# Zero products on TensorE during the first loads, quartered key weights, a finer rotation on GpSimd, and stacking in three lots

**Profile.** How to read it: one execution, slowest core, us unless ns; L and a number is a source line. 1 busy time by engine, 2 the same in 40 slices (tenths; PEclk the granted TensorE clock), 3 DMA queues, 4 the chain that set the end, 5 groups by cost and what they waited for, 6 DMA issues and landing times.

```text
span 545.3 us, 9577 instructions; the slowest of 8 cores (533.4 to 545.3 us)
## 1 busy us (share of the span) xinstructions
PE 485.8 (89%) x3776; PEld 421.9 (77%) x3776; DVE 283.0 (52%) x666; ACT 216.1 (40%) x567; POOL 63.1 (12%) x49
## 2 busy tenths in 40 slices
PE   2989999979999997888899968988999999998596
PEld 2978777669999876666899866767999998776343
DVE  2747776267343468764712567744612223687322
ACT  3510474332122247872323146654111221586220
POOL 0310000032000048302400000003400000000000
PEclk9969999999999998998799977999999999999779
DMA  6640200693479960000249999200445999951720
GB/s 168 196 136 1 98 1 2 242 339 119 161 233 116 147 251 1 1 2 2 77 159 148 114 264 382 100 1 1 154 155 189 197 118 318 323 233 22 288 78 16
DMA packets 18184, 75.70 MB, mean 139 GB/s; under 512 B 3892, under 2 KB 11297, under 8 KB 12892
## 3 DMA queue, kind: packets, MB, share of 16 engines
q1 hardware_dynamic: 18140, 75.08, 50.5%
HBM read 66.00 MB, written 0.20 MB: 121 GB/s over the span
## 4 chain that ended last, share of the span: by engine, by line
PE 74%; DVE 8%; ACT 7%; DMA 6%; issue 3%; SPq 2%; DVEq 0%
PE ring L582 37%; PE wide L885 15%; PE ring L597 9%; DMA keys<-weights 5%; PE wide L720 4%; PE wide L739 2%; PE wide L746 2%; ACT weights L1104 2%; PE ring L687 2%; SPq L494 2%; PE ring L979 1%; DMA first_matrices<-in_wk 1%; DVE negmax L1379 1%; DVE queries_or_hidden L1387 1%; ACT scores_kept L1089 1%
## 5 line engine op out<-in xcount | busy, mean ns | idle before, releaser
L597 PE MATMUL ring<-ident,weights 100*121 100x100 f32 x384 | 67.5, 293 | 13.1 <-ACT weights L1104 11.6
L597 PEld LDWEIGHTS ring<-ident,weights 100*121 100x121 f32 x384 | 54.4, 196 | 22.5 <-ACT weights L1104 18.1
L582 PE MATMUL ring<-xnT,first_matrices 128*128 128x200 f32 x352 | 67.3, 353 | 1.5 <-ACT xnT L1051 0.9
L582 PEld LDWEIGHTS ring<-xnT,first_matrices 128*128 128x128 f32 x352 | 65.0, 204 | 2.2 <-ACT xnT L1051 1.4
L1379 DVE TENSOR_REDUCE negmax<-ring 100x1 f32<-100x361 f32 x96 | 49.5, 525 | 13.9 <-PE ring L582 13.6
L582 PE MATMUL ring<-xnT,expert_slots 128*128 128x200 f32 x320 | 56.1, 332 | 0.0
L1387 DVE COPY queries_or_hidden<-ring 121x300 f32<-121x300 f32 x104 | 47.6, 463 | 13.4 <-PE ring L597 12.8
L582 PEld LDWEIGHTS ring<-xnT,expert_slots 128*128 128x128 f32 x320 | 54.4, 190 | 0.0
L1674 DVE TENSOR_TENSOR queries_or_hidden<-query_parts_or_active,scores_kept 128x400 f32<-128x400 f32 x32 | 25.2, 793 | 52.9 <-ACT query_parts_or_active L1200 52.9
L1104 ACT ACTIVATE weights<-scores_kept,negmax 100x361 f32<-100x361 f32 x64 | 38.0, 594 | 28.9 <-DVE negmax L1376 28.9
L885 PE MATMUL wide<-queries_or_hidden,first_matrices 128*128 128x200 f32 x256 | 48.1, 346 | 0.9 <-DVE queries_or_hidden L1674 0.9
(11 more groups left out here) (230 smaller groups left out, 775.4 us busy)
## 6 DMA issues: line engine op xcount, KB each, us to landing
first_matrices<-in_experts SPq DMA_DIRECT2D x6, 2048.0 KB, 26.8
expert_slots<-in_experts SPq DMA_DIRECT2D x6, 2048.0 KB, 21.1
keys<-weights SPq DMA_DIRECT2D x48, 180.5 KB, 16.3
first_matrices<-in_experts SPq DMA_DIRECT2D x4, 1536.0 KB, 7.0
expert_slots<-in_experts SPq DMA_DIRECT2D x4, 1536.0 KB, 9.9
first_matrices<-in_experts SPq DMA_DIRECT2D x5, 1024.0 KB, 5.1
expert_slots<-in_experts SPq DMA_DIRECT2D x4, 1024.0 KB, 13.3
matrices<-in_matrices SPq DMA_DIRECT2D x3, 1280.0 KB, 16.8
```

Source lines behind the costliest of these rows:

```text
L582: op = pe.matmul(o, l, r, start=first, stop=last)
L597: op = pe.transpose(o, i, ident[0:rows, 0:rows])
```

**Starting point.**

| | before |
|---|---|
| time, median of 3 runs | 543.95 us (540.49 to 559.81) |
| the profiled execution's own time | 547.16 us |
| its span (slowest core, core 3) | 545.3 us |
| spans of cores 0 to 7 | 533.4, 535.4, 534.5, 545.3, 541.7, 536.0, 534.8, 535.9 us |
| granted clock of cores 0 to 7 | 0.961, 0.961, 0.965, 0.946, 0.952, 0.958, 0.961, 0.965 |
| busy: PE, PEld, DVE, ACT, POOL | 485.8, 421.9, 283.0, 216.1, 63.1 us |
| first product of the kernel, core 3 | 10.18 us |
| PE's wait for the stacked keys, whole kernel | 0.6 us, once |

**Computes.**

```python
# x: 16 x 100 x 256, ctx: 16 x 361 x 256, 16 heads
# first layer: 64 dimensions to a head
n = layernorm(x)
k, v = split(ctx @ Wkv)              # 256 -> 1024 keys, 1024 values
x = x + tanh(g0) * (softmax(masked(n @ Wq @ k.T * scale)) @ v @ Wout + bout)
# ... mixture of experts, second layer ...
# third layer: 16 dimensions to a head
kp = rope(ctx @ wk + bk)             # [x1*cos - x2*sin, x2*cos + x1*sin]
kp = kp * rsqrt(mean(kp**2) + eps) * kn_w
scores = rmsnorm(rope(layernorm(x) @ wq + bq)) @ kp.T * scale
```

**Patch.** There are four parts. (1) A tile of zeros is set by VectorE, and TensorE multiplies it with itself 17 times (bf16, 128 rows by 512 columns) into a PSUM bank that nothing has used yet, before it waits for the first operands. (2) The key weights come and are split in four quarters of 256 columns instead of two halves, in the order context 0, quarters 0 and 1, context 1, quarters 2 and 3. (3) GpSimd's first work, the split of the value weights, waits for the norm of x; the rotation, its sum, the squares and two of the sums of squares go tile by tile (6 tiles of 256 columns). (4) Of the third layer's stacking, 4 transfers are issued after the second expert, 4 after the third and 8 after the fourth.

```diff
...
 AHEAD = 3
 PAIRS_AHEAD = 4
 TURNED = 5
-BUSY_PHASE, BUSY_FIRST, BUSY_HEAD = 20, 16, 2
+BUSY_PHASE, BUSY_FIRST, BUSY_HEAD, BUSY_LOADING = 20, 16, 2, 17
 PARTS = 3
 WEIGHT_PARTS = 3
...
     M.active = parts[:, 0:4 * NT].rearrange("p (n t) -> p n t", n=2)
     M.mixedT = parts[:, 4 * NT:(4 + KD) * NT].rearrange("p (k t) -> p k t", k=KD)
     M.ident16 = sb("ident16", [128, 128], BF16)
+    M.still = sb("still", [128, 512], BF16)
     M.negmax = sb("negmax", [S, HEADS_ALL])
     M.total = sb("total", [S, HEADS_ALL])
     M.inv_k = sb("inv_k", [KP, NB * KT, HEADS])
...
     M.moments_ready = steps("moments_ready", norms)
     M.roots_ready = steps("roots_ready", norms)
     M.logs_ready = steps("logs_ready", norms[:5] + ["keys"] + norms[5:9] + ["queries0", "queries1"] + norms[9:])
-    M.ctx_split, M.wk_split = [{n: steps(f"{what}_{n}", range(2)) for n in ("high", "low")} for what in ("ctx", "wk")]
+    M.ctx_split, M.wk_split = [{n: steps(f"{what}_{n}", range(parts)) for n in ("high", "low")} for what, parts in (("ctx", 2), ("wk", 4))]
+    M.still_set = sem("still_set")
     M.wv_split = steps("wv_split", range(2))
     M.first_high = steps("first_high", [n for n in M.order if n.startswith(("k0", "q0"))])
     M.q_squared = sem("q_squared")
...
     M.answers_split = steps("answers_high", range(QUADS))
     M.scattered = sem("scattered")
     M.small_loaded = {n: sem(f"{n}_loaded") for n in M.small}
-    M.loaded = {n: sem(f"{n}_loaded") for n in ("ctx_0", "ctx_1", "x", "wk_0", "wk_1", "wq", "wv_0", "wv_1", "wo", "cos",
+    M.loaded = {n: sem(f"{n}_loaded") for n in ("ctx_0", "ctx_1", "x", "wk_0", "wk_1", "wk_2", "wk_3", "wq", "wv_0", "wv_1", "wo", "cos",
                                                 "sin", "matrices_1", "matrices_2", "matrices_3")}
     M.slot_loaded = [sem(f"slot{n}_loaded") for n in range(SLOTS)]
     M.late_loaded = {(half, e): sem(f"{half}_of_expert_{e}_loaded") for half, e in LATE}
...
         n = slot_number(L, e)
         sp.dma_start(M.slot[n][:, 0:expert_width(L)], A[f"experts{L}"][e]).then_inc(M.slot_loaded[n], 16)
-    def stack_keys():
-
-        for s in range(STACK):
+    def stack_keys(part, parts):
+
+        for s in range(part * STACK // parts, (part + 1) * STACK // parts):
             for m in range(KD):
                 sp.dma_start(M.kstack[16 * s:16 * s + 16, 8 * m:8 * m + 8, :], M.kparts[:, K_PART[s], m, :])\
                     .then_inc(M.k_stacked, 16)
...
                 sp.dma_start(dst, A[name].partition_broadcast(shape[0]) if same else A[name]).then_inc(M.small_loaded[name], 16)
     early = ("gates", "ident", "key_mask", "query_mask")
-    for n in range(2):
-        load(f"ctx_{n}", M.ctxT[:, :, n, :], A["ctxT"][:, :, n, :])
-        load(f"wk_{n}", M.w0["wk"][:, :, n * 512:(n + 1) * 512], A["wk0"][n])
+    for b in range(NB):
+        load(f"ctx_{b}", M.ctxT[:, :, b, :], A["ctxT"][:, :, b, :])
+        for n in (2 * b, 2 * b + 1):
+            load(f"wk_{n}", M.w0["wk"][:, :, n * 256:(n + 1) * 256], A["wk0"][n])
     load("x", M.x[:, :, :], A["x"].rearrange("b s d -> s b d"))
     load_small(early)
     for n in range(2):
...
             wait_used(sp, M, L, e)
             load_expert(*divmod(L * E + e + SLOTS, E))
+            if L == 1 and e in (1, 2):
+                sp.wait_ge(M.k_parts.sem, M.k_parts.at(str(L + 1)))
+                stack_keys(e - 1, 4)
             if e == 3:
                 sp.wait_ge(M.k_parts.sem, M.k_parts.at(str(L + 1)))
-                stack_keys()
+                for part in (0, 1) if L != 1 else (1,):
+                    stack_keys(part, 2)
             if (L, e) == (1, 3):
                 load("matrices_3", M.wset[1][:, :], A["matrices3"])
...
         for n in range(2):
             scatter(1, n)
+    pe.wait_ge(M.still_set, 1)
+    for _ in range(BUSY_LOADING):
+        pe.matmul(M.wide[:, 1, :], M.still[:, 0:128], M.still[:, :], start=True, stop=True)
     for half in range(2):
         for b in range(NB):
             pe.wait_ge(M.ctx_split["low"].sem, M.ctx_split["low"].at(b))
-            pe.wait_ge(M.wk_split["low"].sem, M.wk_split["low"].at(half))
             for m in range(4 * half, 4 * half + 4):
+                pe.wait_ge(M.wk_split["low"].sem, M.wk_split["low"].at(m // 2))
                 name, cols = f"k0.{m}.{b}", slice(m * 128, (m + 1) * 128)
                 split_products(name, bank(M, name)[:, 0:CE],
                                [(M.w_high["wk"][:, k, cols], M.w_low["wk"][:, k, cols], M.ctx_high[:, k, b, :], M.ctx_low[:, k, b, :])
...
                 name = f"k0.{m}.{b}"
                 first_high(name, M.kT0[:, m, b * CE:(b + 1) * CE], bank(M, name)[:, 0:CE])
-    for n in range(2):
-        act.wait_ge(M.loaded[f"ctx_{n}"], 16)
-        act.activation(M.ctx_high[:, :, n, :], M.ctxT[:, :, n, :], ACT.Copy)\
-            .then_inc(M.ctx_split["high"].sem, M.ctx_split["high"].one(n))
-        act.wait_ge(M.loaded[f"wk_{n}"], 16)
-        cols = slice(n * 512, (n + 1) * 512)
-        act.activation(M.w_high["wk"][:, :, cols], M.w0["wk"][:, :, cols], ACT.Copy)\
-            .then_inc(M.wk_split["high"].sem, M.wk_split["high"].one(n))
+    for b in range(NB):
+        act.wait_ge(M.loaded[f"ctx_{b}"], 16)
+        act.activation(M.ctx_high[:, :, b, :], M.ctxT[:, :, b, :], ACT.Copy)\
+            .then_inc(M.ctx_split["high"].sem, M.ctx_split["high"].one(b))
+        for n in (2 * b, 2 * b + 1):
+            act.wait_ge(M.loaded[f"wk_{n}"], 16)
+            cols = slice(n * 256, (n + 1) * 256)
+            act.activation(M.w_high["wk"][:, :, cols], M.w0["wk"][:, :, cols], ACT.Copy)\
+                .then_inc(M.wk_split["high"].sem, M.wk_split["high"].one(n))
     high_keys(0)
     act.wait_ge(M.small_loaded["gates"], 16)
     act.activation(M.tanh[:, :], M.small["gates"][:, :], ACT.Tanh).then_inc(M.tanh_done, 1)
...
     dve.memset(M.eps[:, 0:1], LN_EPS)
     dve.memset(M.eps[:, 1:2], 16 * RMS_EPS).then_inc(M.eps_set, 1)
+    dve.memset(M.still[:, :], 0.0).then_inc(M.still_set, 1)
     def low_keys(half):
...
                     .then_inc(done.sem, done.one(name))
-    for n in range(2):
-        dve.wait_ge(M.ctx_split["high"].sem, M.ctx_split["high"].at(n))
-        dve.tensor_tensor(M.ctx_low[:, :, n, :], M.ctxT[:, :, n, :], M.ctx_high[:, :, n, :].bitcast(F32), ALU.subtract)\
-            .then_inc(M.ctx_split["low"].sem, M.ctx_split["low"].one(n))
-        dve.wait_ge(M.wk_split["high"].sem, M.wk_split["high"].at(n))
-        cols = slice(n * 512, (n + 1) * 512)
-        dve.tensor_tensor(M.w_low["wk"][:, :, cols], M.w0["wk"][:, :, cols], M.w_high["wk"][:, :, cols].bitcast(F32), ALU.subtract)\
-            .then_inc(M.wk_split["low"].sem, M.wk_split["low"].one(n))
+    for b in range(NB):
+        dve.wait_ge(M.ctx_split["high"].sem, M.ctx_split["high"].at(b))
+        dve.tensor_tensor(M.ctx_low[:, :, b, :], M.ctxT[:, :, b, :], M.ctx_high[:, :, b, :].bitcast(F32), ALU.subtract)\
+            .then_inc(M.ctx_split["low"].sem, M.ctx_split["low"].one(b))
+        for n in (2 * b, 2 * b + 1):
+            dve.wait_ge(M.wk_split["high"].sem, M.wk_split["high"].at(n))
+            cols = slice(n * 256, (n + 1) * 256)
+            dve.tensor_tensor(M.w_low["wk"][:, :, cols], M.w0["wk"][:, :, cols], M.w_high["wk"][:, :, cols].bitcast(F32), ALU.subtract)\
+                .then_inc(M.wk_split["low"].sem, M.wk_split["low"].one(n))
     low_keys(0)
     dve.wait_ge(M.small_loaded["key_mask"], 16)
...
         pool.wait_ge(M.emptied["dve"].sem, M.emptied["dve"].at(f"kn2.{NB * KT // 2 - 1}"))
         pool.wait_ge(M.loaded["cos"], 16)
         pool.wait_ge(M.loaded["sin"], 16)
-        for b in range(NB):
-            t = slice(b * KT, (b + 1) * KT)
-            pool.tensor_tensor(M.rot_c[:, t, :], M.rot[:, t, :], M.cos, ALU.mult)
-
-            def half(buf, n):
-                return buf.rearrange("p t (m a w) -> p (t m) a w", m=KD, a=2)[:, :, n, :]
-
+        tiles = range(NB * KT)
+
+        def half(buf, n):
+            return buf.rearrange("p (m a w) -> p m a w", m=KD, a=2)[:, :, n, :]
+
+        for t in tiles:
+            pool.tensor_tensor(M.rot_c[:, t, :], M.rot[:, t, :], M.cos[:, t % KT, :], ALU.mult)
             for n in range(2):
-                op = pool.tensor_tensor(half(M.rot_s[:, t, :], n), half(M.rot[:, t, :], 1 - n),
-                                        half(M.sin, n), ALU.mult)
+                op = pool.tensor_tensor(half(M.rot_s[:, t, :], n), half(M.rot[:, t, :], 1 - n), half(M.sin[:, t % KT, :], n), ALU.mult)
         then(op)
-        pool.tensor_tensor(M.rot, M.rot_c, M.rot_s, ALU.add).then_inc(M.k_rotated.sem, M.k_rotated.one("sum"))
+        for t in tiles:
+            op = pool.tensor_tensor(M.rot[:, t, :], M.rot_c[:, t, :], M.rot_s[:, t, :], ALU.add)
+        op.then_inc(M.k_rotated.sem, M.k_rotated.one("sum"))
         pool.wait_ge(M.k_rotated.sem, M.k_rotated.at("sum"))
-        then(pool.tensor_tensor(M.squares, M.rot, M.rot, ALU.mult))
-
```

(21 more changed lines are left out.)

**After the run.** The edit cost 0.77% of the run time.

The changed kernel takes 547.06 us (median; 545.04 to 564.08, 9 runs) against 543.95 us (540.49 upward, 9 runs) before. The ratio is 1.0077, with a 95% interval of 1.0052 to 1.0101: slower by about 4 us. I had forecast 532 us.

The account below looks back on a forecast made before the run. The start was taken as bound first by arrival and splitting of the key weights, then by TensorE. Terms 1.5 + 2 + 8 + 1.5 = 13, less about 1 for VectorE's setup, gave 12 us: 532 us, range 526 to 539.

Parts of the forecast that it names:

- The start-up of the key weights: Kernel start, bound by key weights' arrival and splitting, then TensorE: quarters bring first weights earlier, 1.5 us; zero products some 2 us.
- The term for the zeros: At the start, zero products bring TensorE to full pace before real ones; the slow 4 to 5 us give back some 2 us.
- GpSimd's split of the value weights behind the norm: At x's norm and the values: slow cores behave like core 0, 7 to 9 us for core 3, capped at about 8.
- Small loads: At the start, VectorE's setup waits for small loads and may now hold the ring: about 1 us lost.
- The finer rotation: In the rotation, smaller GpSimd steps shorten VectorE's 2.20 us operation and its like: 1.5 us.
- The stacking: Earlier stacking of the third layer's keys: worth at most the 0.6 us PE waits for it; counted as nothing.
- The way to the other side: Extra GpSimd instructions and later value split hold TensorE at values and second layer, clock falls: about 545 us; slower by over 2% 0.03.

**Why the prediction was wrong.**

The main cause of the measured outcome is the stacking in three lots: of the 16 transfers that stack the third layer's keys, 8 now go out among the loads of the second layer's last experts, and no longer behind them. By itself, in the old kernel, this takes the time to 1.019 of what it was (1.013 to 1.025), about 10 us. Taken out of the changed kernel it brings 547 us down to 533.3 and 535.0 us, 0.982 of the kernel before (0.976 to 0.987), so there it costs 12 to 14 us. The rest of the change gains about 10 us; the lots take it back and a little more.

- **The start-up of the key weights.** Forecast: 1.5 us for key weights in quarters and 2 us for the zero products on TensorE. With quarters VectorE's split of the first piece went from 1.24 to 0.68 us, and the first product came 1.7 to 3.6 us earlier on the eight cores. Products start every 0.17 us from the first real one where the zeros are there, every 0.30 us where they are not. The mechanisms hold. The term for the zeros was probably too large: it counted 4 to 5 us at the slow pace, and in the kernel with quarters and without zeros the slow pace lasted 2.9 us on core 3, worth an estimated 1.2 us (nine products at 0.30 instead of 0.17 us). By time the share of the zeros is open (one run of 536.32 us without them against 533.29 and 534.95 us).
- **GpSimd's split of the value weights behind the norm.** Forecast: the two slow cores, 3 and 4, behave like the others, worth about 8 us. They did behave so: the first product of the values moved from 42.0 us on both to 30.7 and 32.4 us. On core 3 the norm went from 3.50 to 0.74 us; on core 4 two small operations ahead of the norm went from 2.02 and 1.76 us to 0.16 us each. The Trainium skill, "SBUF — State Buffer", section "SBUF: two separate sides", says that GpSimd and VectorE share a pair of ports that one of them locks for a whole instruction. The trace agrees: the two operations of core 3's norm took 1.08 and 2.50 us beside GpSimd operations of 1.04 and 2.34 us, and 0.74 us together without them. The size of the term is less sure. It was read from an execution of 547.16 us, 3.2 us above the median of 543.95 from which the forecast was counted, and no run took this part alone.
- **Small loads.** Forecast: 1 us lost, because VectorE's setup waits for small loads and may hold up the PSUM banks. It came so, on four of the eight cores: VectorE stands up to 3.4 us for the 0.2 KB query mask, and PE up to 2.7 us behind it. These cores start on the values at 32.4 to 34.9 us, the other four at 30.4 to 31.3.
- **The finer rotation.** Forecast: 1.5 us. On core 0 VectorE's operation of 2.20 us beside it went to 0.93 and one of 1.59 us to 0.58, and TensorE's granted clock between 200 and 220 us from 0.83 to 1.00. No run took this part alone.
- **All parts but the lots together** gave about 10 us where the sum had 12.
- **The stacking: the step that failed.** The prediction said that earlier stacking "is worth at most the 0.6 us that PE waits for it; I count nothing". It priced the part by the wait it might remove and not by the loads beside which the transfers would run. The seventh and eighth experts' loads went from 4.7 and 8.3 us to 14.8 and 19.4 us on core 0, and TensorE, which had waited for none of them, waited 6.1 us on that core and up to 8.4 on others; with the slower products behind each wait the loss is 9.6 to 12.7 us on the eight cores. The windows of the old kernel already had the price: 114 GB/s at a full DMA share while only stacking ran, against 298 GB/s at 0.70 for an expert's load.
- **The way to the other side.** I named GpSimd's added instructions and a late value split as what could bring 545 us. The time came out near that, but by another mechanism; with one lot and all of GpSimd's instructions kept the kernel took 533.3 and 535.0 us.

**What to carry to other kernels.**

Before moving a transfer earlier, ask which loads are issued just behind it, which are still under way just ahead of it, and how much slack they have: a short wait at the far end (0.6 us here) is the most that can be won, and every one of these loads can lose. Price a transfer by the time for which it fills the DMA engines, not by its bytes. And undo the parts of a change one at a time: the gain of three parts was hidden here behind the loss of one.

**What the runs showed of the hardware.**

- In the second layer TensorE came back from the longer waits at a lower pace, and not from the short ones. On core 0, after waits of 2.77 and 3.30 us 16 products took 4.65 and 4.66 us, with a granted clock of 0.52 between 282 and 285 us; with only the first four transfers early the wait was 1.14 us and they took 2.97 behind it, and 2.87 without a wait. So the two waits cost 4.6 and 5.1 us. Over the eight cores of the changed kernel all sixteen waits there (2.57 to 4.94 us) had slower products behind them (4.36 to 5.70 us for 16).
- The length of a wait does not decide it alone. Near the start of the same execution core 6 stood 2.74 us and went on at a granted clock of 1.00 with a product every 0.17 us, while core 2 stood 2.26 us and went on with one every 0.30 us, at 0.60 between 24 and 27 us.
- Products with zeros for operands brought TensorE to its full pace: 17 of them in 5.58 us, then 1.0 us idle, and the first real products started every 0.17 us instead of every 0.30, although the profile shows a granted clock of 1.00 in both cases.
- A load of 1 MB that landed in 4.7 us took 14.8 us with four transfers of 180.5 KB ahead of it and four behind. Another, with four of them behind it and none ahead, took 10.2 us instead of 4.8.
